# Second layer of a graph network: the addition of x on VectorE, a fused one-hot, and the norm's weights folded into the second weight

## The chip, the cores and the metric

One core of one Trainium2 chip. The metric is the device time of one execution of the kernel, in microseconds. The engines are TensorE (PE), VectorE (DVE), ScalarE (ACT), GpSimd (POOL) and SyncE (SP). Each works through its own queue of instructions in the order written; they wait for one another by semaphores. DMA transfers are issued from a queue too, and take a place in it: SP's, ScalarE's (ACTq in the profile) or GpSimd's.

## The reference

x has 50000 rows of 128 f32; src and dst are 25000 edges, sorted by dst. Two layers, in float32:

```python
h = maximum(layernorm(x), 0)
for l in range(2):
    x_i, x_j = h[dst], h[src]
    m = leaky(concat([x_i, x_j - x_i]) @ W1[l] + b1[l]) @ W2[l] + b2[l]
    h = segment_sum(m, dst, num_segments=50000)
    h = leaky((h - mean(h)) * rsqrt(var(h) + 1e-5) * g[l] + b[l])   # per row
return x + h
```

leaky(v) is v where v >= 0 and 0.01 v elsewhere.

## The kernel before

The edges go in 49 groups of 4 tiles of 128 (K = 4). As most nodes have no edge, the sums and the norm are computed per edge slot: for each slot PE sums the messages of all edges with the same dst by a matmul with a matrix of equalities (e_same). The finished rows, with the node's number in column 128 (written only at the last edge of a node), go to DRAM (b_rows, from e_rows). Then the nodes are made in 98 windows of 512 (4 x 128): 112 rows of b_rows are loaded into w_win for each 128 nodes, a one-hot matrix w_oh (node number against column 128) places them by a matmul into the bank b_p ("place", L902), and a 113th row supplies the value of a node without edges.

Both layers are software pipelines written out by hand: in step s each engine works on another group, each at its own distance. For layer 1, R1 = 4, and in step s:

- GpSimd: four indirect gathers of rows of h by src for group s+2 (L583), then the addition of x for the two windows of the step (L597), into the ring x_ring.
- PE: spreads the dst line of group s (L995), z = h1T @ w1d (L1002), place of the first window, L1013 (second bias, times edge counts, start of the bank b_e) and L1016 (four matmuls of e_yT with w2c, in f32, eight passes) for group t = s-3, sum_same for group s-1 (L922, L910), place of the second window.
- ScalarE: stores of the output for two windows (L469), first copy of the node bank to e_v (raise_nodes, L618), store of the rows (L490), four Squares with a sum each over b_e (L710), copy of e_yT (L717), square root of the variance (L720), the node number column (mark_last, L625), second L618, loads of x for two windows (L454).
- VectorE: reciprocal of the root (L862), four products e_rows = b_e * 1/root * g (L866), leaky for two windows (L856), z + x_j (L877), leaky into e_m (L882), e_same in two halves (L750), then for each of two windows w_rel = column 128 minus 512 w (L735, 4 values a partition) and w_oh = (node_iota == w_rel) (L738).
- SP: loads of lines, counts, and eight window loads a step (L531).

w2c is W2 of layer 1 with the mean of each of its rows taken off, so that what L1016 leaves in b_e already has mean zero, and only the division by the root and the weight g are left to apply. b_e is one bank: L1013 of group t waits until the rows of group t-1 have been read from it (rows_made). rooted, inv_made, rows_made, m_finished and squared are the semaphores of this exchange.

Layer 0 is alike, with eight gathers a step of 1.25 us from start to start, its own norm of the gathered rows, and the same one_hot.

The lines printed here are those of the functions that the change touches.

Of the kernel before, what the change touches and what calls it, by code (L numbers as in the profile page):

```python
# [30 lines left out]
def build(nc, x, src, dst, weights, out):  # L31
# [31 lines left out]
    with ExitStack() as ctx:  # L63
# [35 lines left out]
        part_f = over(28, [PARTS, 2, D])  # L99
        part_b = over(29, [PARTS, 2, D // 2]).bitcast(BF16)  # L100
# [8 lines left out]
        w2c = sb("w2c", [P, D])  # L109
        g_row = sb("g_row", [P, D])  # L110
# [17 lines left out]
        bias_rows = sb("bias_rows", [PARTS, 2, D], BF16)  # L128
        node_iota = sb("node_iota", [P, K, P])
        group_neg = sb("group_neg", [P, NODE_GROUPS])  # L130
# [34 lines left out]
        MASKS = 9  # L165
# [50 lines left out]
        b2_block = sb("b2_block", [K * PARTS, K, D], BF16)  # L216
# [8 lines left out]
        w_rel = sb("w_rel", [P, RW, K])  # L225
# [34 lines left out]
        rows_summed, rows_made, last_set = sem("rows_summed"), per_layer("rows_made"), sem("last_set")  # L260
# [3 lines left out]
        rel_made, oh_made = per_layer("rel_made"), per_layer("oh_made")  # L264
# [4 lines left out]
        b_y = (psum[3], psum[4])  # L269

# [222 lines left out]
        def sp_fast(sp):  # L493
# [44 lines left out]
            for s in range(-2, STEPS[0] + 1):  # L538
                if s == 4:
                    sp.wait_ge(consts_made, 1)  # L540
                    for k in range(K):
                        sp.dma_start(b2_block[k * PARTS:(k + 1) * PARTS, k, :], bias_rows[:, 1, :]).then_inc(block_out, 16)
                    sp.dma_start(w_win[W:W + 1, :, :, 0:D].rearrange("p w k d -> p (w k) d"), const_rows[0:1, 0, :].unsqueeze(1).to_broadcast([1, RW * K, D])).then_inc(const_out, 16)
# [42 lines left out]
        def pool_fast(pool):  # L586
# [4 lines left out]
            for s in range(-2, STEPS[1] + 1):  # L591
                if active(s + 2):
                    gather(pool, 1, s + 2)
                for w in windows(s - R1 - 5):
                    pool.wait_ge(nodes_made, NODE_GROUPS + w + 1)
                    pool.wait_ge(x_in[w % RQ], 16 * uses(w, RQ) + loads_of(w) - 16)
                    pool.tensor_tensor(x_ring[w % RQ], t_ring[w % RT], x_ring[w % RQ], ALU.add).then_inc(nodes_raised, 1)  # L597
# [9 lines left out]
        def scalar_fast(act):  # L607
# [87 lines left out]
            for s in range(STEPS[1] + 1):  # L695
                t, y, n, u = s - 2, s - 3, s - R1, s - R1 - 4
                for w in windows(s - R1 - 6):
                    act.wait_ge(nodes_raised, w + 1)
                    store_nodes(act, 1, w)
                for w in windows(u)[0:1]:  # L700
# [3 lines left out]
                if active(y):  # L704
# [4 lines left out]
                    for k in range(K):  # L709
                        last = nc.scalar.activation(e_yn[:, k, :], b_e[:, k, :], ACT.Square, accum_out=q_sum[:, y % 2, k:k + 1])  # L710
# [7 lines left out]
                if active(y):  # L718
# [3 lines left out]
                    mark_last(1, y).then_inc(last_set, 1)  # L722
# [5 lines left out]
        def vector_fast(dve):  # L728

            def one_hot(l, w):  # L730
                dve.wait_ge(win_in[w % RW], 64 * in_layer(l, w, RW, NODE_GROUPS))
                need(dve, placed[l], w - RH + 1)
                if l == 1 and w < RH:
                    dve.wait_ge(placed[0], NODE_GROUPS)
                nc.vector.tensor_scalar(w_rel[0:W, w % RW, :], w_win[0:W, w % RW, :, D], group_neg[0:W, w:w + 1], None,  # L735
                                        ALU.add).then_inc(rel_made[l], 1)
                dve.wait_ge(rel_made[l], w + 1)
                nc.vector.tensor_tensor(w_oh[0:W, w % RH, :, :], node_iota[0:W, :, :],  # L738
                                        w_rel[0:W, w % RW, :].unsqueeze(2).to_broadcast([W, K, P]), ALU.is_equal).then_inc(oh_made[l], 1)
# [19 lines left out]
            def derive_rows():  # L759
# [8 lines left out]
                nc.vector.tensor_copy(g_row[:, :], vecs[:, 1, 2, :])  # L768
                step(nc.vector.tensor_copy(part_f[:, :, :], vecs[0:PARTS, :, 1, :]))
# [4 lines left out]
                nc.vector.tensor_scalar(w2c[:, :], w2[1][:, :], q_inv[:, 0, 0:1], None, ALU.subtract)  # L774
                step(nc.vector.tensor_scalar(part_f[:, 1, :], part_f[:, 1, :], q_inv[0:PARTS, 0, 1:2], None, ALU.subtract))
                for p in range(PARTS):
# [80 lines left out]

            for s in range(STEPS[1]):
                n, o, u = s - R1, s - R1 - 3, s - R1 - 5
                if active(n):  # L860
                    dve.wait_ge(rooted[1], n + 1)
                    nc.vector.reciprocal(q_inv[:, n % 2, :], q_root[:, n % 2, :]).then_inc(inv_made[1], 1)  # L862
                    dve.wait_ge(inv_made[1], n + 1)
                    dve.wait_ge(last_set, n + 1)
# [432 lines left out]
```

## Time and profile before

| | |
|---|---|
| three timed runs | median 1071.1 us, from 1056.6 to 1097.2 |
| profiled execution | 1063.3 us |
| its span, first to last instruction | 1061.5 us |
| mean granted TensorE clock | 0.915 |
| busy: PE, VectorE, ScalarE, GpSimd | 870.5, 830.8, 597.6, 740.3 us |
| layer 0, layer 1 | to about 590 us, from about 630 us |

Busy time counts instructions that compute and GpSimd's gathers. DMA issues of ScalarE and SP are listed in the timeline (ACTq, SPq), but are not busy time. PE's busy time covers its pipeline, so full does not mean at its peak. A time in brackets in a timeline is idle time just before the instruction and what released it. A granted clock of 1 is 2.4 GHz, 0.5 is 1.2 GHz.

### The profile page before, as it was taken

The numbers are of one execution on the slowest core, as the hardware profiler recorded it, in microseconds if no ns is written. First come the engines' busy times: TensorE is split into PE (matmuls) and PEld (weight loads), VectorE is DVE, ScalarE is ACT, GpSimd is POOL, SyncE is SP. The second block draws the span as 40 slices with busy tenths as digits, with TensorE's granted clock in tenths as the row PEclk, the third lists the DMA queues.
The fourth block names the chain that finished last, engine by engine and source line by source line (L and its number), as shares of the span: only waits on it lengthen the run. The fifth ranks groups of instructions, "written<-read, shape, count | busy, mean of one in ns | idle before, by whom it ended". The sixth has DMA issues, their size and how long they took to land.

```text
span 1061.5 us, 21951 instructions
## 1 busy us (share of the span) xinstructions
PE 870.5 (82%) x5756; PEld 711.8 (67%) x5756; DVE 830.8 (78%) x2330; ACT 597.6 (56%) x1632; POOL 740.3 (70%) x705
## 2 busy tenths in 40 slices
PE   1577779898889889898897449988998998989864
PEld 1345567777767777777776337876777777777753
DVE  6675577788868787787866214899999999999985
ACT  0144878888868888888887211433433433433431
POOL 4877777777777777777710027788888888888544
PEclk9997989999989999999999655999999899999965
DMA  1222568877778878888865532899999999998996
GB/s 38 81 76 75 122 140 209 210 196 210 201 183 192 212 195 213 209 196 213 201 150 146 146 105 63 201 248 276 248 245 260 242 270 247 264 262 236 263 267 179
DMA packets 338395, 204.11 MB, mean 192 GB/s; under 512 B 32986, under 2 KB 322589, under 8 KB 338269
## 3 DMA queue, kind: packets, MB, share of 16 engines
q1 hardware_dynamic: 190397, 99.95, 39.5%
q10 hardware_dynamic: 129056, 64.16, 21.3%
q0 software_dynamic: 18816, 38.57, 13.4%
q8 instruction: 48, 0.79, 0.3%
q14 instruction: 78, 0.64, 0.2%
HBM read 124.92 MB, written 77.62 MB: 191 GB/s over the span
## 4 chain that ended last, share of the span: by engine, by line
POOL 60%; issue 27%; DMA 3%; SPq 3%; PE 3%; ACT 2%; DVE 1%; POOLq 0%; ACTq 0%; DVEq 0%
POOL e_x L583 32%; POOL e_x L576 17%; POOL e_x L597 6%; POOL w_out L597 4%; SPq L531 2%; POOL e_zs L597 1%; DMA b_rows<-e_rows 1%; PE psum L902 1%; DMA e_x<-in_x,src_cols 1%; DMA h_rows<-w_out 1%; DMA e_h1T<-in_dst 1%; ACT e_n L633 0%; SPq L528 0%; SPq L1032 0%; ACT w_out L613 0%
## 5 line engine op out<-in xcount | busy, mean ns | idle before, releaser
L583 POOL DMA_INDIRECT e_x<-h_rows,src_cols x196 | 211.8, 1081 | 145.9 <-DMA h_rows<-w_out 91.8
L902 PE MATMUL psum<-w_win,w_oh 113*128 113x128 f32 x1568 | 237.3, 299 | 40.1 <-ACT w_out L613 22.7
L902 PEld LDWEIGHTS psum<-w_win,w_oh 113*128 113x128 f32 x1568 | 214.5, 212 | 51.2 <-issue 27.4
L576 POOL DMA_INDIRECT e_x<-in_x,dst_idx x196 | 196.6, 1003 | 73.1 <-issue 58.8
L583 POOL DMA_INDIRECT e_x<-in_x,src_cols x196 | 201.1, 1026 | 59.8 <-issue 59.8
L618 ACT ACTIVATE e_v<-psum 128x512 f32<-128x512 f32 x98 | 58.6, 597 | 216.0 <-PE psum L902 75.8
L910 PE MATMUL psum<-e_same,e_m 128*128 128x136 f32 (+2 forms) x1168 | 178.8, 300 | 0.0
L910 PEld LDWEIGHTS psum<-e_same,e_m 128*128 128x128 f32 x1168 | 157.3, 206 | 23.8 <-issue 20.9
L738 DVE TENSOR_TENSOR w_oh<-node_iota,w_rel 112x512 f32<-112x512 f32 x196 | 143.0, 729 | 6.8
L735 DVE TENSOR_SCALAR w_rel<-w_win,group_neg 112x4 f32<-112x4 f32 x196 | 121.6, 620 | 29.6 <-DMA w_win<-b_rows 29.6
L799 DVE BATCH_NORM_STATS2 n_stats<-e_x 128x6 f32<-128x128 f32 x392 | 80.4, 278 | 51.2 <-DMA e_x<-in_x,src_cols 50.0
L633 ACT ACTIVATE e_n<-e_x,n_shift,n_inv 128x128 f32<-128x128 f32 x196 | 80.4, 489 | 0.6 <-DVE n_shift L833 0.5
L613 ACT ACTIVATE w_out<-psum 128x512 f32<-128x512 f32 x98 | 58.3, 595 | 37.6 <-DMA h_rows<-w_out 18.0
L664 ACT ACTIVATE e_yn<-psum,n_shift,n_inv 128x128 f32<-128x128 f32 x196 | 73.5, 461 | 5.6 <-DVE n_shift L833 5.6
L710 ACT ACTIVATE e_yn<-psum 128x128 f32<-128x128 f32 x196 | 51.4, 277 | 38.5 <-PE psum L1016 38.5
L969 PEld LDWEIGHTS psum<-w,e_h1T 128*128 128x128 f32 x392 | 50.9, 192 | 25.8 <-issue 20.1
L942 PE MATMUL psum<-w,e_hidT 128*128 128x128 f32 x392 | 56.7, 292 | 11.0 <-DVE e_hidT L847 11.0
L956 PE MATMUL psum<-ident,e_n 128*128 128x128 f32 x196 | 32.3, 290 | 38.0 <-ACT e_hT L643 38.0
L942 PEld LDWEIGHTS psum<-w,e_hidT 128*128 128x128 f32 x392 | 51.8, 206 | 15.1 <-issue 10.3
L1002 PE MATMUL psum<-w1d,e_h1T 128*128 128x128 f32 x392 | 61.4, 304 | 0.0
L678 ACT ACTIVATE e_v<-psum,high_b,vec_col 128x512 f32<-128x512 f32 x49 | 38.1, 777 | 40.5 <-PE psum L977 40.5
L1002 PEld LDWEIGHTS psum<-w1d,e_h1T 128*128 128x128 f32 x392 | 51.5, 205 | 13.0 <-issue 13.0
(164 smaller groups left out, 1637.2 us busy)
## 6 DMA issues: line engine op xcount, KB each, us to landing
w_win<-b_rows SPq DMA_DIRECT2D x784, 56.4 KB
h_rows<-w_out SPq DMA_DIRECT2D x98, 256.0 KB
e_line<-dst_lines SPq DMA_DIRECT2D x49, 288.0 KB
b_rows<-e_rows SPq DMA_DIRECT2D x49, 258.0 KB
b_rows<-e_rows ACTq DMA_DIRECT2D x49, 258.0 KB
e_x<-in_x ACTq DMA_DIRECT2D x49, 256.0 KB, 4.0
out<-e_x ACTq DMA_DIRECT2D x49, 256.0 KB, 4.8
w_out<-in_x ACTq DMA_DIRECT2D x36, 256.0 KB, 4.4
```

The lines of the kernel that those rows point to most:

```text
L576: pool.indirect_dma_start(e_x[:, slot, 0, k, :], None, table, bass.IndirectOffsetOnAxis(dst_idx[:, g * K + k:g * K + k + 1], 0)).then_inc( ...
L583: pool.indirect_dma_start(e_x[:, slot, 1, k, :], None, table, bass.IndirectOffsetOnAxis(src_cols[:, g * K + k:g * K + k + 1], 0)).then_inc ...
L597: pool.tensor_tensor(x_ring[w % RQ], t_ring[w % RT], x_ring[w % RQ], ALU.add).then_inc(nodes_raised, 1)
L633: last = nc.scalar.activation(e_n[:, 0, k, :], e_x[:, g1 % RX, 0, k, :], ACT.Identity, bias=n_shift[:, 4 + k:5 + k], scale=n_inv[:, 4 + k: ...
L664: last = nc.scalar.activation(e_yn[:, k, :], b_e[:, k, :], ACT.Identity, bias=n_shift[:, k:k + 1], scale=n_inv[:, k:k + 1])
L735: nc.vector.tensor_scalar(w_rel[0:W, w % RW, :], w_win[0:W, w % RW, :, D], group_neg[0:W, w:w + 1], None, ALU.add).then_inc(rel_made[l], 1)
L738: nc.vector.tensor_tensor(w_oh[0:W, w % RH, :, :], node_iota[0:W, :, :], w_rel[0:W, w % RW, :].unsqueeze(2).to_broadcast([W, K, P]), ALU.i ...
L799: of_x = nc.vector.bn_stats(n_stats[:, 4 + 4 * c + k, :], e_x[:, s % RX, c, k, :])
L902: last = nc.tensor.matmul(b_p[:, j, :], w_oh[0:W + 1, w % RH, j, :], w_win[0:W + 1, w % RW, j, 0:D], start=True, stop=True)
L910: return nc.tensor.matmul(flat(b_y[bank % 2])[:, at:at + hi - lo], e_m[:, g % RM, k, :], e_same[:, g % RM, k, lo:hi], start=False, stop=stop)
L942: last = nc.tensor.matmul(b_m[:, k, :], e_hidT[:, k * P:k * P + P], w2[0][:, :], start=True, stop=True)
L1002: last = nc.tensor.matmul(b_h[:, k, :], e_h1T[:, s, k * P:k * P + P], w1d[1][:, :], start=True, stop=True)
```

## The change

In layer 1 only, but for the one-hot, which is in both:

- The addition of x moves from GpSimd to VectorE (add_x, after e_m and before e_same of the same step).
- w_rel and its semaphore go; w_oh is one scalar_tensor_tensor, (node_iota + 512 w) == column 128.
- g no longer stands in the row product. The second weight is made twice, w2cg = [w2c, w2c * g], 256 columns. The result of a group fills two banks (b_pair), with the plain half for the Squares and the half with g for the rows. The second bias is made in both forms as well (b2_block), so L1013 becomes two matmuls of 512 columns.
- The rows are then b_pair's second half times 1/root, done by ScalarE in four Copies with a scale column, placed after the stores of the output and before the first raise_nodes of the step.

```diff
@@ -96,8 +96,8 @@
...
-        part_f = over(28, [PARTS, 2, D])
-        part_b = over(29, [PARTS, 2, D // 2]).bitcast(BF16)
+        part_f = over(28, [PARTS, 3, D])
+        part_b = h1_flat[0:PARTS, 14 * COLS + P:14 * COLS + P + 3 * D // 2].bitcast(BF16).rearrange("p (a d) -> p a d", a=3)
@@ -106,8 +106,8 @@
...
-        w2c = sb("w2c", [P, D])
-        g_row = sb("g_row", [P, D])
+        w2cg = sb("w2cg", [P, 2, D])
+        w2c = w2cg[:, 0, :]
@@ -213,7 +212,7 @@
...
-        b2_block = sb("b2_block", [K * PARTS, K, D], BF16)
+        b2_block = sb("b2_block", [K * PARTS, K, 2, D], BF16)
@@ -257,16 +255,17 @@
...
-        rows_summed, rows_made, last_set = sem("rows_summed"), per_layer("rows_made"), sem("last_set")
+        rows_summed, rows_made = sem("rows_summed"), per_layer("rows_made")
...
-        rel_made, oh_made = per_layer("rel_made"), per_layer("oh_made")
+        oh_made = per_layer("oh_made")
...
+        b_pair = (b_e, b_f)
@@ -539,7 +538,7 @@
...
-                        sp.dma_start(b2_block[k * PARTS:(k + 1) * PARTS, k, :], bias_rows[:, 1, :]).then_inc(block_out, 16)
+                        sp.dma_start(b2_block[k * PARTS:(k + 1) * PARTS, k, :, :], bias_rows[:, 1:3, :]).then_inc(block_out, 16)
@@ -591,10 +590,6 @@
...
                     gather(pool, 1, s + 2)
-                for w in windows(s - R1 - 5):
-                    pool.wait_ge(nodes_made, NODE_GROUPS + w + 1)
-                    pool.wait_ge(x_in[w % RQ], 16 * uses(w, RQ) + loads_of(w) - 16)
-                    pool.tensor_tensor(x_ring[w % RQ], t_ring[w % RT], x_ring[w % RQ], ALU.add).then_inc(nodes_raised, 1)
 
@@ -697,6 +692,12 @@
...
                     act.wait_ge(nodes_raised, w + 1)
                     store_nodes(act, 1, w)
+                if active(n):
+                    act.wait_ge(inv_made[1], n + 1)
+                    for k in range(K):
+                        last = nc.scalar.activation(e_rows[:, n % RP, k, 0:D], b_pair[k // 2][:, k % 2 * 2 + 1, :], ACT.Copy,
+                                                    scale=q_inv[:, n % 2, k:k + 1])
+                    last.then_inc(rows_made[1], 1)
                 for w in windows(u)[0:1]:
                     raise_nodes(w)
@@ -707,7 +708,7 @@
...
-                        last = nc.scalar.activation(e_yn[:, k, :], b_e[:, k, :], ACT.Square, accum_out=q_sum[:, y % 2, k:k + 1])
+                        last = nc.scalar.activation(e_yn[:, k, :], b_pair[k // 2][:, k % 2 * 2, :], ACT.Square, accum_out=q_sum[:, y % 2, k:k + 1])
@@ -719,7 +720,7 @@
...
-                    mark_last(1, y).then_inc(last_set, 1)
+                    mark_last(1, y)
@@ -732,11 +733,9 @@
...
                     dve.wait_ge(placed[0], NODE_GROUPS)
-                nc.vector.tensor_scalar(w_rel[0:W, w % RW, :], w_win[0:W, w % RW, :, D], group_neg[0:W, w:w + 1], None,
-                                        ALU.add).then_inc(rel_made[l], 1)
-                dve.wait_ge(rel_made[l], w + 1)
-                nc.vector.tensor_tensor(w_oh[0:W, w % RH, :, :], node_iota[0:W, :, :],
-                                        w_rel[0:W, w % RW, :].unsqueeze(2).to_broadcast([W, K, P]), ALU.is_equal).then_inc(oh_made[l], 1)
+                nc.vector.scalar_tensor_tensor(w_oh[0:W, w % RH, :, :], node_iota[0:W, :, :], float(w * COLS),
+                                               w_win[0:W, w % RW, :, D].unsqueeze(2).to_broadcast([W, K, P]),
+                                               ALU.add, ALU.is_equal).then_inc(oh_made[l], 1)
 
@@ -765,14 +764,15 @@
...
-                nc.vector.tensor_copy(g_row[:, :], vecs[:, 1, 2, :])
-                step(nc.vector.tensor_copy(part_f[:, :, :], vecs[0:PARTS, :, 1, :]))
+                step(nc.vector.tensor_copy(part_f[:, 0:2, :], vecs[0:PARTS, :, 1, :]))
...
-                nc.vector.tensor_scalar(w2c[:, :], w2[1][:, :], q_inv[:, 0, 0:1], None, ALU.subtract)
+                nc.vector.tensor_scalar(w2c, w2[1][:, :], q_inv[:, 0, 0:1], None, ALU.subtract)
...
+                nc.vector.tensor_tensor(w2cg[:, 1, :], w2c, vecs[:, 1, 2, :], ALU.mult)
+                step(nc.vector.tensor_tensor(part_f[:, 2, :], part_f[:, 1, :], vecs[0:PARTS, 1, 2, :], ALU.mult))
@@ -855,17 +855,17 @@
...
                 nc.vector.scalar_tensor_tensor(t_ring[w % RT], p_all, SLOPE, p_all, ALU.mult, ALU.max).then_inc(nodes_made, 1)
 
+            def add_x(w):
+                dve.wait_ge(nodes_made, NODE_GROUPS + w + 1)
+                dve.wait_ge(x_in[w % RQ], 16 * uses(w, RQ) + loads_of(w) - 16)
+                nc.vector.tensor_tensor(x_ring[w % RQ], t_ring[w % RT], x_ring[w % RQ], ALU.add).then_inc(nodes_raised, 1)
+
             for s in range(STEPS[1]):
                 n, o, u = s - R1, s - R1 - 3, s - R1 - 5
                 if active(n):
                     dve.wait_ge(rooted[1], n + 1)
+                    need(dve, rows_made[1], n - 1)
                     nc.vector.reciprocal(q_inv[:, n % 2, :], q_root[:, n % 2, :]).then_inc(inv_made[1], 1)
-                    dve.wait_ge(inv_made[1], n + 1)
-                    dve.wait_ge(last_set, n + 1)
-                    for k in range(K):
-                        last = nc.vector.scalar_tensor_tensor(e_rows[:, n % RP, k, 0:D], b_e[:, k, :], q_inv[:, n % 2, k:k + 1],
-                                                              g_row[:, :], ALU.mult, ALU.mult)
-                    last.then_inc(rows_made[1], 1)
                 for w in windows(u):
                     leaky_nodes(w)
@@ -881,6 +881,9 @@
...
                     nc.vector.scalar_tensor_tensor(e_m[:, s % RM, :, :], z_rows[:, :, :], SLOPE, z_rows[:, :, :],
                                                    ALU.mult, ALU.max).then_inc(hid_made[1], 1)
+                for w in windows(u):
+                    add_x(w)
+                if active(s):
                     same(1, s)
                 for w in windows(o):
@@ -1007,13 +1010,18 @@
...
                     if t == 0:
                         pe.wait_ge(y_normed, GROUPS)
+                        pe.wait_ge(scaled, GROUPS)
+                        pe.wait_ge(rows_made[0], GROUPS)
                     pe.wait_ge(count_in[t % RC], 16 * in_layer(1, t, RC, GROUPS))
                     if t == 0:
                         pe.wait_ge(block_out, 16 * K)
-                    nc.tensor.matmul(flat(b_e), e_count[:, t % RC, 0:P], b2_block[:, :, :].rearrange("p k d -> p (k d)"), start=True, stop=False)
+                    for h in range(2):
+                        nc.tensor.matmul(flat(b_pair[h]), e_count[:, t % RC, 0:P],
+                                         b2_block[:, 2 * h:2 * h + 2, :, :].rearrange("p k a d -> p (k a d)"), start=True, stop=False)
                     pe.wait_ge(yT_copied[1], t + 1)
                     for k in range(K):
-                        last = nc.tensor.matmul(b_e[:, k, :], e_yT[:, k * P:k * P + P], w2c[:, :], start=False, stop=(k == K - 1))
+                        last = nc.tensor.matmul(b_pair[k // 2][:, k % 2 * 2:k % 2 * 2 + 2, :].rearrange("p a d -> p (a d)"), e_yT[:, k * P:k * P + P],
+                                                w2cg[:, :, :].rearrange("p a d -> p (a d)"), start=False, stop=(k % 2 == 1))
                     last.then_inc(m_finished, 1)
                 if active(y):
...
```

## Rows read from the trace of the kernel before

**Rows 1.** Windows view: stretch, its length, busy of each engine, PEclk, DMA share, GB/s.
```profile
200.00:300.00 100.00, 91.66 (x649) 76.09 (x648) 78.59 (x282) 87.63 (x199) 76.53 (x78) 1.00 0.79 204
850.00:900.00 50.00, 45.49 (x301) 37.53 (x299) 49.13 (x92) 19.23 (x79) 43.27 (x38) 0.93 0.99 262
```

**Rows 2.** The chain of work that ended last, one step of layer 1.
```profile
802.82 1.44 POOL e_x L583
...
808.21 1.28 POOL w_out L597
809.50 1.22 POOL e_zs L597
...
810.87 1.44 POOL e_x L583
```

**Rows 3.** Timeline of VectorE, one step: start us, us, what.
```profile
806.66 0.68 DVE L877 TENSOR_TENSOR e_hidT<-psum,e_x 128x512 f32<-128x512 f32 x1
...
808.72 2.03 DVE L735 TENSOR_SCALAR w_rel<-w_win,group_neg 112x4 f32<-112x4 f32 x1
...
811.39 0.22 DVE L735 TENSOR_SCALAR w_rel<-w_win,group_neg 112x4 f32<-112x4 f32 x1
...
812.47 1.13 DVE L866 SCALAR_TENSOR_TENSOR e_rows<-psum,q_inv,g_row 128x128 f32<-128x128 f32 x4
813.51 1.28 DVE L856 SCALAR_TENSOR_TENSOR e_n<-e_v 128x512 f32<-128x512 f32 x2
```

**Rows 4.** Timeline of ScalarE and its DMA issues, the same step.
```profile
807.24 0.28 ACT L710 ACTIVATE e_yn<-psum 128x128 f32<-128x128 f32 x1 [0.41 <-PE psum L1016]
...
808.73 0.32 ACT L720 ACTIVATE q_root<-q_sum,eps_col 128x4 f32<-128x4 f32 x1
...
810.05 0.60 ACT L618 ACTIVATE e_v<-psum 128x512 f32<-128x512 f32 x1 [0.90 <-PE psum L902]
810.06 1.02 ACTq L454 DMA_DIRECT2D e_x<-in_x  x2
...
811.67 0.53 ACTq L469 DMA_DIRECT2D out<-e_zs  x1
```

**Rows 5.** Timeline of PE, the same step.
```profile
806.05 1.16 PE L1016 MATMUL psum<-w2c,e_yT 128*128 128x128 f32 x8
...
808.96 1.05 PE L902 MATMUL psum<-w_win,w_oh 113*128 113x128 f32 x8
...
811.53 1.16 PE L902 MATMUL psum<-w_win,w_oh 113*128 113x128 f32 x8
813.65 0.38 PE L1013 MATMUL psum<-b_block,e_count 12*128 12x512 bf16 x1 [0.96 <-DVE e_rows L866]
813.97 1.16 PE L1016 MATMUL psum<-w2c,e_yT 128*128 128x128 f32 x8
```

**Rows 6.** The page's costliest groups: ScalarE with column operands.
```profile
L664 ACT ACTIVATE e_yn<-psum,n_shift,n_inv 128x128 f32<-128x128 f32 x196 | 73.5, 461 | 5.6 <-DVE n_shift L833 5.6
...
L678 ACT ACTIVATE e_v<-psum,high_b,vec_col 128x512 f32<-128x512 f32 x49 | 38.1, 777 | 40.5 <-PE psum L977 40.5
```

**Rows 7.** Timeline of PE in layer 0: two matmuls of 512 columns.
```profile
302.57 1.02 PE L962 MATMUL psum<-e_hT,w 128*128 128x512 f32 x2
303.43 1.02 PE L964 MATMUL psum<-e_hT,w1d 128*128 128x512 f32 x2
```

**Rows 8.** Timeline of VectorE in the fill of layer 1.
```profile
668.27 0.69 DVE L877 TENSOR_TENSOR e_hidT<-psum,e_x 128x512 f32<-128x512 f32 x1 [0.16 <-PE psum L1002]
...
671.52 0.18 DVE L862 RECIPROCAL q_inv<-q_root 128x4 f32<-128x4 f32 x1 [1.10 <-ACT q_root L720]
...
673.03 0.69 DVE L877 TENSOR_TENSOR e_hidT<-psum,e_x 128x512 f32<-128x512 f32 x1 [0.17 <-PE psum L1002]
```

**Rows 9.** Timeline of layer 0: a gather that starts inside L822.
```profile
386.38 0.68 DVE L822 TENSOR_TENSOR e_h1T<-e_v 128x512 f32<-128x512 f32 x1
...
386.72 1.16 POOL L583 DMA_INDIRECT e_x<-in_x,src_cols  x1 [0.30 <-issue]
```

More of the change, by code:

```diff
@@ L127, in build @@
         zero_row = sb("zero_row", [1, COLS], BF16)
-        bias_rows = sb("bias_rows", [PARTS, 2, D], BF16)
+        bias_rows = sb("bias_rows", [PARTS, 3, D], BF16)
         node_iota = sb("node_iota", [P, K, P])
-        group_neg = sb("group_neg", [P, NODE_GROUPS])
         eps_col = sb("eps_col", [P, 1])
@@ L164, in build @@
         line_out = sem("line_out")
-        MASKS = 9
+        MASKS = 8
         CONSTS = 11
@@ L224, in build @@
         w_win = sb("w_win", [P, RW, K, D + 1])
-        w_rel = sb("w_rel", [P, RW, K])
         w_oh = sb("w_oh", [P, RH, K, P])
@@ L1090, in _ @@
                       allow_small_or_imprecise_dtypes=True).then_inc(masks_made, 1)
-            pool.iota(group_neg[:, :], pattern=[[-COLS, NODE_GROUPS]], base=0, channel_multiplier=0,
-                      allow_small_or_imprecise_dtypes=True).then_inc(masks_made, 1)
             pool.affine_select(out=earlier[:, :], in_=earlier[:, :], compare_op=ALU.is_gt, fill=0.0, base=0,
@@ L1144, in _ @@
             nc.vector.memset(blank[:, :], -1.0).then_inc(consts_set, 1)
-            nc.vector.memset(b2_block[:, :, :], 0.0).then_inc(consts_set, 1)
+            nc.vector.memset(b2_block[:, :, :, :], 0.0).then_inc(consts_set, 1)
             nc.vector.memset(part_weights[:, :], 1.0).then_inc(consts_set, 1)
```

## Prediction

> **What bounds the kernel now.** I read the windows view first [rows 1]. In the stretch from 200 to 300 us, which is layer 0, PE and ScalarE are the fullest; from 850 to 900, which is layer 1, VectorE is busy 49.13 of 50 us and GpSimd 43.27, ScalarE only 19.23. Busy alone does not say who holds whom, so the chain of work comes second [rows 2]: in layer 1 it never leaves GpSimd. Four gathers and two adds of x fill it from one gather at 802.82 to the same gather at 810.87: a step lasts 8.05 us. VectorE looks just as full, but its timeline [rows 3] shows a 112x4 addition, w_rel, that takes 2.03 us and ends at 810.75, when the second GpSimd add (809.50 for 1.22) ends. That addition is mostly a wait; VectorE's own work is about 6.2 us. Rows of the chain also show that the bound of layer 0 is GpSimd (gathers back to back), so work taken off VectorE there is worth nothing by itself.
>
> Third, I followed who makes the PSUM tile of L1016 ready again, because the change puts a new engine into that loop. Its members in order of time, with m for the end of L1016 (806.05 + 1.16 = 807.21) [rows 5]: four Squares on ScalarE from m + 0.03, square root at m + 1.52 [rows 4], reciprocal and the four row products on VectorE [rows 3], then L1013 and L1016 on PE for the next group [rows 5]. Now this loop has slack only because GpSimd is slower. In the fill of layer 1, before windows exist, it is the bound: VectorE waits 1.10 us for the square root, and the steps are 673.03 - 668.27 = 4.76 us [rows 8]. The sum 1.48 (PE) + 1.02 (Squares) + 0.5 (yT) + 0.32 (root) + 0.2 (reciprocal) + 1.13 (rows) gives 4.65 and so reproduces it.
>
> **The change part by part.** A step of layer 1, all at the full clock.
>
> GpSimd loses both adds (8.21 to 10.71 in the chain, 2.5 us): 8.05 - 2.5 = 5.5 us remain. It is no longer a bound.
>
> VectorE loses w_rel twice (2.03 and 0.22), and the row products (1.13 busy, 1.04 from start to start). It gains two 512-wide additions from SBUF. The nearest rows are L856 with two such operations in 1.28 and L877 with 0.68, so +1.28 (bounds 1.2 and 1.4). The fused one-hot is one pass of the kind of L856 over the same 112x512, so I leave it at L877's 0.68: zero against the old TENSOR_TENSOR (-0.05 to +0.1 each). 8.05 - 2.25 - 1.04 + 1.28 = 6.0 us. No longer a bound either.
>
> PE pays. L1016 becomes 256 columns wide: 1024 more columns over its eight passes. In layer 0, L962 streams 1024 columns of f32 and the next, L964, starts 303.43 - 302.57 = 0.86 us later [rows 7]: +0.86 (bounds: nothing if weight loads set the pace, as they nearly do at 128 columns; 1.16 if each column costs what it costs in L1016 [rows 5]). I take 0.86, measured on the same element type. The second L1013 of 512 bf16 columns: L1016 starts 0.32 after L1013 [rows 5], so 0.2 to 0.38; I take 0.25. PE: +1.11 a step. From L1013 to the end of L1016 is now 813.65 to 815.13, 1.48 us; it becomes 2.59.
>
> ScalarE gains four 128x128 Copies with a scale column. Without a column operand 512 elements take 0.60 us and a Square of 128 takes 0.28 [rows 4]; with two such operands 512 take 0.777 and 128 take 0.461 [rows 6]. Four back to back cost 0.8 at best and 1.50 at worst (four of 0.46 less their overlap); a single column operand stands between them: 1.15 us. Busy, ScalarE goes from 39% to some 50%. That looks free, and here is where I think it isn't: the program puts the Copies behind the stores of x, and those behind the loads of x, and those behind the second copy of the node bank. None of these counts as busy.
>
> Walk that chain from m. PE goes on to sum_same and the second place of the step: 808.96 + 1.05 = 810.01, m + 2.80 [rows 5]. ScalarE's second L618 waits for it and starts at 810.05. Its two loads of x take 1.02, its two stores of the output end at 811.67 + 0.53 = 812.20, m + 4.99 [rows 4]. Today nothing of the loop waits for this, as the row products are VectorE's. After the change: 4.99 + 0.05 (handing over) + 1.15 (Copies) + 0.05 + 2.59 (L1013 to L1016) = 8.83 us until the next m. VectorE's reciprocal is ready long before (m + 2). PE meanwhile has finished the first place at 811.53 + 1.16 = 812.69, m + 5.48, and waits 0.76 us for the rows; the first place, the z product and the line product are covered by ScalarE's issues. So the step goes from 8.05 to 8.83, and the freed time of GpSimd and VectorE becomes idle time.
>
> Of 49 groups some 6 fall in the fill and 43 in steps with windows. 43 x 0.78 = +33.5 us. In the fill the loop is the bound today, and it gains 1.11 of PE and 1.15 - 1.13 of rows: 6 x 1.13 = +6.8 us.
>
> **The clock.** From 850 to 900 the granted clock is 0.93 on the mean [rows 1]: PE spends about a seventh of layer 1 at 1.2 GHz. Today GpSimd sets the pace and hides this. In the new loop PE's share is 2.80 + 2.59 = 5.39 us, and 5.39/0.93 - 5.39 = 0.41 us a step, +17.6 us over 43. Bounds: zero if PE stays at 2.4 GHz, double if the new wait of 0.76 us makes it fall more often.
>
> **The rest.** The one-time row preparation has two small operations more and one less and wider copies, about 1 us of VectorE while layer 0 fills, where it waits for gathers anyway; without that cover +1. One iota less ahead of the first loads, -0.2. At the end a 512-wide add takes 0.7 in place of 1.3: -0.6. b2_block's DMAs are twice as wide, once, hidden.
>
> In layer 0 the only part is w_rel going, and w_oh moving up. A gather that starts inside a VectorE operation with two SBUF inputs is held: the gather at 386.72 started inside L822 (386.38 to 387.06) and took 1.16 where 0.94 is usual [rows 9]. Moving w_oh by 0.3 to 0.5 us may end a collision or make one: 49 times -0.2 to +0.55, so -10 to +27 us; nothing says which, I take zero.
>
> The Trainium skill (SBUF — State Buffer, Who interferes with whom) says that a VectorE instruction with two SBUF inputs contends with a GpSimd instruction that reads SBUF, and one in a 2-port mode with any, with an exclusive lock. By that rule the trace's 2.03 us for w_rel is such a wait, and the trace agrees; by it the new adds on VectorE could also hold gathers of layer 1, where 2.5 us of freed GpSimd time cover it.
>
> Sum: 33.5 + 17.6 + 6.8 - 0.6 = +57.3 us. The profiled execution took 1063.3, so 1120.6. I say **1120 us**. The three timed runs have their median at 1071.1, 8 us above the profiled one, and lie from 1056.6 to 1097.2, so the sum is worth no more than some 10 us from that alone. I take 2% as what can be told from no change.
>
> **Rivals.**
> 1. PE becomes the bound, not ScalarE's queue (the Copies go out sooner than I think, or the issues don't hold them). From one L1016 to the next PE passes 813.97 - 806.05 = 7.92 us, of which 0.96 is the wait for the rows [rows 5]: 6.96 of its own, + 1.11 is 8.07. A PE that hardly waits stays at 2.4 GHz, as from 200 to 300 us, where it is granted 1.00 [rows 1]. 43 x (8.07 - 8.05) + 6.8 - 0.6 = +7: 1070 us. At 0.93 it would be 8.7 and 1097, which is nearly the forecast. For it: the GpSimd chain really goes. Against: the order of ScalarE's instructions is fixed, each in its queue. Chance 0.24 for everything from 1050 to 1085; it decides if the Copies' loop is under some 8.1 us.
> 2. The wider columns are free on PE and the Copies too; then the gathers (5.5), VectorE (6.0) and PE's 6.96 leave the transfers, whose share is 0.99 at 262 GB/s [rows 1]: some 7.4 us a step. 43 x -0.65: 1035 us. Against: [rows 7]. Chance 0.06.
> 3. The forecast's loop, and the fused operations, which read two SBUF inputs without the short w_rel between them, hold one gather more a step in layer 0: the hold in [rows 9] was 0.22 for 0.34 us of L822 that was left, so a whole one of 0.69 costs up to 0.57, and 49 x 0.57 = +28: 1148 us. The Trainium skill (SBUF — State Buffer, Who interferes with whom) gives the rule. Chance 0.10.
>
> **How the numbers follow.** The forecast alone has 0.60, with its own range 1088 (clock free, Copies at 0.8) to 1142. Faster 0.06, same 0.24, slower 0.70. The range goes from 1064 to 1148: it leaves out rival 2 and part of 1, and the upper half of 3.
>
> **What would show it.** In layer 1 steps of 8.6 to 9.3 us; GpSimd with idle time at each step, gathers waiting for z_made; VectorE about 65% busy; w_rel gone; add_x of 0.69; L1016 taking about 2.0 for eight; PE's L1013 waiting 0.5 to 1.2 us for ScalarE's Copies; the chain of work on ScalarE's issues and PE. Wrong if L1013 waits for nothing (rival 1), or L1016 stays near 1.2 us (rival 2).

## The result

Ten timed runs of each kernel: before, a median of 1065.96 us; changed, 1135.45 us (1121.42 to 1151.5), 69.5 more. In some executions of every kernel, the two profiled ones of this section among them, the granted clock is lower and the time longer; ratios, and executions called comparable, leave these out, and medians count all. The ratio is 1.0708, with a 95% interval from 1.0631 to 1.0784: slower, by about 75 us. The profiled execution of the changed kernel took 1146.4 us, 11 above its median, so its differences from the kernel before add up to more than the timed ones (span 1144.4 against 1061.5, 82.9).

Where it went, from the starts of e_m (L882) in both timelines. For the changed kernel its row gives least, middle and longest duration in ns, then the first and the last start in us:

```profile
L882 DVE SCALAR_TENSOR_TENSOR e_m<-e_hidT x49: 691/692/693, 665.0 to 1074.9; 128x512 f32<-128x512 f32 x49
```

| stretch | before | changed | difference |
|---|---|---|---|
| start to the first e_m of layer 1 | 633.6 | 665.0 | +31.4 |
| ten steps of fill | 61.0 | 73.2 | +12.2 |
| 38 steps with windows | 304.9 | 336.7 | +31.8 |
| last e_m to the end | 62.0 | 69.5 | +7.5 |

Not all of this belongs to the change: the granted clock in the changed kernel's trace stayed at 0.50 until 707 us, 42 us into the fill, where before it rose at 660 us, 26 us into it. The first experiment below has the same layer 1 at a better clock.

The windows view of the changed kernel, beside [rows 1], first says which engines have been set free. Columns: stretch, its length, busy time of PE, PE's weight loads, VectorE, ScalarE and GpSimd, granted clock, DMA share, GB/s.

```profile
200.00:300.00 100.00, 83.17 (x579) 67.67 (x578) 68.91 (x248) 79.39 (x179) 78.37 (x72) 1.00 0.74 186
850.00:900.00 50.00, 43.54 (x285) 34.32 (x284) 33.47 (x62) 24.36 (x102) 23.02 (x23) 1.00 0.85 230
```

In layer 1 VectorE falls from 49 to 33 us of 50 and GpSimd from 43 to 23. PE, the fullest now, does not rise. In layer 0 everything but GpSimd is less busy than before: each engine waits more, and GpSimd spends the time in its gathers. The costliest groups of the page show the same (count | busy us, mean ns | idle before):

```profile
L582 POOL DMA_INDIRECT e_x<-h_rows,src_cols x196 | 199.9, 1020 | 280.7 <-DVE e_hidT L877 140.3
L582 POOL DMA_INDIRECT e_x<-in_x,src_cols x196 | 227.0, 1158 | 59.7 <-issue 55.8
...
L575 POOL DMA_INDIRECT e_x<-in_x,dst_idx x196 | 201.0, 1026 | 73.2 <-issue 56.7
...
L1023 PE MATMUL psum<-w2cg,e_yT 128*128 128x256 f32 x392 | 107.2, 421 | 0.0
...
L698 ACT ACTIVATE e_rows<-psum,q_inv 128x128 f32<-128x128 f32 x196 | 55.9, 368 | 68.1 <-issue 64.2
```

A gather of x by src takes 1158 ns on the mean, in the page of the kernel before 1026. The wide L1023 takes 421 ns a pass, a Copy 368.

The loop of one step in layer 1, ScalarE first, beside [rows 4]:

```profile
885.21 0.28 ACT L711 ACTIVATE e_yn<-psum 128x128 f32<-128x128 f32 x1 [2.13 <-PE psum L1023]
...
886.70 0.32 ACT L721 ACTIVATE q_root<-q_sum,eps_col 128x4 f32<-128x4 f32 x1
...
888.02 0.60 ACT L613 ACTIVATE e_v<-psum 128x512 f32<-128x512 f32 x1 [0.90 <-PE psum L905]
...
889.01 1.07 ACTq L468 DMA_DIRECT2D out<-e_x  x2
890.14 1.14 ACT L698 ACTIVATE e_rows<-psum,q_inv 128x128 f32<-128x128 f32 x4 [1.52 <-issue]
```

and PE, beside [rows 5]:

```profile
883.18 1.99 PE L1023 MATMUL psum<-w2cg,e_yT 128*128 128x256 f32 x8
...
886.93 1.05 PE L905 MATMUL psum<-w_win,w_oh 113*128 113x128 f32 x8
...
889.25 1.06 PE L905 MATMUL psum<-w_win,w_oh 113*128 113x128 f32 x8
891.33 0.60 PE L1019 MATMUL psum<-b_block,e_count 12*128 12x512 bf16 x2 [1.02 <-ACT e_rows L698]
891.86 1.99 PE L1023 MATMUL psum<-w2cg,e_yT 128*128 128x256 f32 x8
```

m, the end of L1023, is 883.18 + 1.99 = 885.17. The second place ends at 886.93 + 1.05 = 887.98 (m + 2.81), the second L613 starts at 888.02, the stores end at 889.01 + 1.07 = 890.08 (m + 4.91), the Copies run from 890.14 to 891.28, L1019 starts at 891.33, and the next m is 893.85: 8.68 us. 26 of the last 38 intervals between two e_m are within 0.01 of 8.68. VectorE in the same step, beside [rows 3]:

```profile
887.06 0.18 DVE L868 RECIPROCAL q_inv<-q_root 128x4 f32<-128x4 f32 x1 [1.73 <-ACT q_root L721]
...
889.46 0.69 DVE L877 TENSOR_TENSOR e_hidT<-psum,e_x 128x512 f32<-128x512 f32 x1
...
890.79 1.29 DVE L861 TENSOR_TENSOR w_out<-e_n,w_out 128x512 f32<-128x512 f32 x2
...
892.73 1.28 DVE L736 SCALAR_TENSOR_TENSOR w_oh<-node_iota,w_win 112x512 f32<-112x512 f32 x2
```

The reciprocal is done at 887.24, 2.9 us before the Copies start; what ScalarE has before them are four DMA issues. GpSimd's adds are on VectorE in 1.29 for two, w_rel is gone. And the waits from 720 to 1050 us (who waited for whom, us in total, times, longest):

```profile
POOL e_x L582 <- DVE e_hidT L877: 135.8, 37, 7.7
```

```profile
PE psum L1019 <- ACT e_rows L698: 37.8, 35, 1.9
```

GpSimd, which was the whole chain in [rows 2], idles 136 us there; PE waits for the Copies at each step.

Layer 0 is the other half. From 306 to 310 us:

```profile
306.97 2.12 POOL L582 DMA_INDIRECT e_x<-in_x,src_cols  x1 [0.30 <-issue]
306.99 1.29 DVE L736 SCALAR_TENSOR_TENSOR w_oh<-node_iota,w_win 112x512 f32<-112x512 f32 x2
...
308.19 0.75 DVE L847 SCALAR_TENSOR_TENSOR e_hidT<-psum,vec_col,e_zs 128x512 f32<-128x512 f32 x1
```

Two fused one-hots run as one stretch of 1.29 us; the gather that starts with them takes 2.12 where 0.94 is usual. From 100 to 560 us 33 of 332 gathers take over 1.5 us, in the kernel before none of 336.

### The profile page after: what moved, and what is told of

Read it like the earlier page. It is cut to its first block, busy times and chain, and to the rows that moved or that the text cites. A ratio compares the mean times of both kernels' runs of the same rounds, so it can differ in the third digit from the quotient of the medians.

```text
span 1144.4 us, 21852 instructions
## 1 busy us (share of the span) xinstructions
PE 913.4 (80%) x5805; PEld 722.5 (63%) x5805; DVE 715.3 (63%) x2037; ACT 648.9 (57%) x1828; POOL 631.2 (55%) x606
## 4 chain that ended last, share of the span: by engine, by line
PE 29%; POOL 23%; ACT 12%; issue 11%; DMA 10%; ACTq 6%; DVE 5%; SPq 3%; POOLq 0%; DVEq 0%
POOL e_x L582 14%; PE psum L1023 9%; POOL e_x L575 8%; PE psum L913 8%; DMA e_x<-in_x,src_cols 6%; PE psum L905 5%; ACT e_rows L698 4%; ACTq L468 4%; PE psum L1019 3%; ACT e_n L628 2%; ACTq L453 2%; DVE n_stats L799 2%; SPq L530 2%; DMA b_rows<-e_rows 2%; ACT e_v L613 2%
## 5 line engine op out<-in xcount | busy, mean ns | idle before, releaser
L582 POOL DMA_INDIRECT e_x<-h_rows,src_cols x196 | 199.9, 1020 | 280.7 <-DVE e_hidT L877 140.3
L582 POOL DMA_INDIRECT e_x<-in_x,src_cols x196 | 227.0, 1158 | 59.7 <-issue 55.8
L905 PE MATMUL psum<-w_win,w_oh 113*128 113x128 f32 x1568 | 226.6, 291 | 35.7 <-ACT w_out L608 21.9
L575 POOL DMA_INDIRECT e_x<-in_x,dst_idx x196 | 201.0, 1026 | 73.2 <-issue 56.7
L736 DVE SCALAR_TENSOR_TENSOR w_oh<-node_iota,w_win 112x512 f32<-112x512 f32 x196 | 126.8, 684 | 37.4 <-DMA w_win<-b_rows 37.2
L1023 PE MATMUL psum<-w2cg,e_yT 128*128 128x256 f32 x392 | 107.2, 421 | 0.0
L1023 PEld LDWEIGHTS psum<-w2cg,e_yT 128*128 128x128 f32 x392 | 76.1, 204 | 31.8 <-issue 22.3
L613 ACT ACTIVATE e_v<-psum 128x512 f32<-128x512 f32 x98 | 59.2, 604 | 64.3 <-PE psum L905 58.7
L698 ACT ACTIVATE e_rows<-psum,q_inv 128x128 f32<-128x128 f32 x196 | 55.9, 368 | 68.1 <-issue 64.2
L608 ACT ACTIVATE w_out<-psum 128x512 f32<-128x512 f32 x98 | 58.1, 593 | 36.5 <-DMA h_rows<-w_out 17.7
L868 DVE RECIPROCAL q_inv<-q_root 128x4 f32<-128x4 f32 x49 | 8.7, 178 | 103.7 <-ACT q_root L721 101.8
L1019 PE MATMUL psum<-b_block,e_count 12*128 12x512 bf16 x98 | 31.0, 397 | 45.7 <-ACT e_rows L698 45.7
L972 PE MATMUL psum<-w,e_h1T 128*128 128x128 f32 x392 | 53.9, 281 | 16.0 <-DVE e_h1T L822 16.0
```

The lines of the kernel that those rows point to most:

```text
L575: pool.indirect_dma_start(e_x[:, slot, 0, k, :], None, table, bass.IndirectOffsetOnAxis(dst_idx[:, g * K + k:g * K + k + 1], 0)).then_inc( ...
L582: pool.indirect_dma_start(e_x[:, slot, 1, k, :], None, table, bass.IndirectOffsetOnAxis(src_cols[:, g * K + k:g * K + k + 1], 0)).then_inc ...
L613: nc.scalar.activation(e_v[:, w % 2, :], flat(b_p), ACT.Copy).then_inc(nodes_sloped, 1)
L698: last = nc.scalar.activation(e_rows[:, n % RP, k, 0:D], b_pair[k // 2][:, k % 2 * 2 + 1, :], ACT.Copy, scale=q_inv[:, n % 2, k:k + 1])
L736: nc.vector.scalar_tensor_tensor(w_oh[0:W, w % RH, :, :], node_iota[0:W, :, :], float(w * COLS), w_win[0:W, w % RW, :, D].unsqueeze(2).to_ ...
L905: last = nc.tensor.matmul(b_p[:, j, :], w_oh[0:W + 1, w % RH, j, :], w_win[0:W + 1, w % RW, j, 0:D], start=True, stop=True)
```

## The experiments

Times are medians of four executions unless another number is given. The cuts of code are shortened; "first e_m" is the start of the first L882 (or its line there) of layer 1.

**The one-hot of layer 0 in two operations again.**

```diff
-    w_oh = (node_iota + w * COLS) == w_win[..., D]          # one operation
+    if l == 0: w_rel = w_win[..., D] - w * COLS; w_oh = node_iota == w_rel
```

> The changed kernel, with the one-hot of layer 0 in two operations again (w_rel, then w_oh); layer 1 stays fused. Theory A (two fused one-hots back to back are one unbroken 1.28 us of a VectorE operation with two SBUF inputs, and hold the gather that starts at that moment; w_rel between them let the gather in): first z + x_j of layer 1 comes 31 us earlier, as in the kernel before (633.6 in place of 665.0 us), no gather of layer 0 over 1.5 us; 1135 - 31 = 1104 us. Theory B (layer 0 got longer by something else: the wider row preparation, ScalarE's order, the memory): no change, 1130 to 1140 us.

Measured: 1100.1 us (ratio to the kernel before 1.0425, from 1.031 to 1.054); first e_m at 633.7; the gathers of rows by src from 100 to 560 us back to 1.013 us on the mean from 1.146. Theory A. All of the 31 us of layer 0 is the fused one-hot.

Layer 1 is that of the changed kernel, and here its 38 steps ran at a granted clock of 1.00: the fill took 62.5 us, the 38 steps 331.3, the end 67.4. Over the kernel before that is 1.5 + 26.4 + 5.4 = 33.3 us, where the table above has 51.5. The other 18 us, 10.7 of them in the fill, go with the lower clock of the changed kernel's profiled execution.

**The Copies ahead of the stores.**

```diff
 for s in range(STEPS[1] + 1):
-    stores of x + h for two windows
     wait inv_made; four Copies into e_rows
+    stores of x + h for two windows
```

> The changed kernel, with the four row Copies of ScalarE ahead of the two output stores of the same step, nothing else moved. Theory A (the loop through ScalarE's queue sets the step of layer 1: m, second place, second L613, two loads, two stores, Copies, L1019 and L1023): the two stores (1.07 us) leave the loop, 8.68 - 1.07 = 7.61, where PE itself then has nearly no wait left (8.68 - 1.03 = 7.65): steps of 7.7 us, 43 x -0.98 = -42, 1093 us. Theory B (PE's wider matmuls are the bound): no change, 1135 us. Theory C (VectorE's reciprocal or the Copies themselves): no change either, and the Copies would wait for L868.

Measured: 1089.7 us (1.028, from 1.013 to 1.042), 46 us less than the changed kernel. Most steps are 7.59 to 7.62 us. PE no longer waits. The windows view from 750 to 1000:

```profile
750.00:1000.00 250.00, 248.25 (x1599) 194.86 (x1597) 194.83 (x360) 137.96 (x556) 135.68 (x132) 1.00 1.03 268
```

PE is busy 248 of 250 us at a granted clock of 1.00. The DMA share is 1.03 as well, so the transfers are a rival for the 7.6 us; the run with narrow matmuls in this order, below, has steps of 6.54. So with the stores out of the loop the step ends at PE's own work, which the wide matmuls have made longer; rival 1 of the prediction is what comes next, at 7.6 and not 8.07 us.

**Narrow matmuls again.** The rows are made from the plain half: g is left out of layer 1's rows.

```diff
-    for h in range(2): L1019 into b_pair[h], 512 columns
-    for k in range(K): L1023, e_yT x w2cg, 256 columns
+    L1019 into b_e, 512 columns;  for k in range(K): e_yT x w2c, 128 columns
```

> The changed kernel, with L1019 and L1023 as before (one matmul of 512 bf16 columns, four of 128 columns in one bank); the rows are made from the plain half, so the norm's weight g is left out of layer 1's rows. Prices what PE pays. Theory A: L1023 back from 1.99 to 1.16 us and one L1019 of 0.22 less, so the loop loses 1.1 us: steps of 7.6 us, 49 x -1.1 = -54, 1081 us. Theory B (the wider columns ride in PE's waits, the Copies alone made the step longer): steps stay at 8.3 to 8.7, under -20 us, 1115 to 1135 us.

Measured: 1133.5 us (1.063, from 1.042 to 1.085): against the 1.0708 of the wide ones no gain can be told. The time is in the range of theory B, but not for its reason. The profiled execution took 1115, the least of the four. PE's timeline from 880 to 898 us:

```profile
880.73 0.39 PE L1018 MATMUL psum<-b_block,e_count 12*128 12x512 bf16 x1 [1.02 <-ACT e_rows L698]
...
882.45 2.71 PE L913 MATMUL psum<-e_same,e_m 128*128 128x8 f32 x12
884.95 1.71 PE L905 MATMUL psum<-w_win,w_oh 113*128 113x128 f32 x8
...
890.01 0.38 PE L1018 MATMUL psum<-b_block,e_count 12*128 12x512 bf16 x1 [1.03 <-ACT e_rows L698]
...
891.73 1.67 PE L913 MATMUL psum<-e_same,e_m 128*128 128x8 f32 x12
893.24 1.05 PE L905 MATMUL psum<-w_win,w_oh 113*128 113x128 f32 x8
...
897.64 0.39 PE L1018 MATMUL psum<-b_block,e_count 12*128 12x512 bf16 x1 [1.02 <-ACT e_rows L698]
```

From 890.01 to 897.64 a step is 7.63 us, as theory A had it (8.68 - 1.05). The step ahead of it, from 880.73 to 890.01, is 9.28: the same sum_same takes 2.71 in place of 1.67 and the place 1.71 in place of 1.05. That is the lower clock: from 883 to 886 us it is granted 0.50. The mean granted clock from 750 to 1000 us is 0.88, against 0.98 in the changed kernel. PE waits about 1.02 us a step in both, but in a shorter step, and 17 of the last 38 steps take over 9 us. The 38 steps took 323.5 us, where the same loop with wide matmuls took 331.3 at a clock of 1.00 (first experiment): 8 of a possible 40 us. The mechanism of the loop holds, and the clock took back most of what it gave.

**The same with the Copies ahead of the stores.**

> The changed kernel with the row Copies ahead of the stores and L1019 and L1023 narrow as in the kernel before; the norm's weight g is left out of layer 1's rows. With the wide matmuls and the same order a step was 7.60 us, PE never waited, and its granted clock was 1.00. Theory A (there PE's own work sets the step, and 1.1 us of it is the wide part): steps of 6.6 to 6.9 us where the clock is full; PE then waits again for the rows. Whether the mean gains as well depends on the granted clock: with it at 1.00, 43 x -0.8 = -34 against 1090, 1056 us; with it at 0.9 as in the narrow kernel with the old order, half of that or less, 1075 to 1085. Theory B (the transfers, 269 GB/s at a share over 1, set 7.6): steps stay at 7.5 to 7.6, 1090 us.

Measured: 1075.4 us (1.015, from 1.005 to 1.025), in the range foreseen for a clock of 0.9. That is 14 us less than with wide matmuls, though the two intervals overlap. Steps at full clock and without waits are 6.54 us long, of which PE is idle for none, so the wide part is 1.05 us of PE's own work and the transfers don't hold every step at 7.6. But 12 of the 38 steps take over 9 us, and all 38 took 296.2 us, against 291.7 with wide matmuls in this order: none of the 1.05 us a step arrives there. The fill took 55.1 us against 78.0; the wide kernel's clock was 0.50 up to 716 us.

Two things go with the long steps. The mean granted clock from 750 to 1000 us is 0.90 in place of 1.00. And VectorE, which in this stretch never waited for the loads of windows with the wide matmuls in this order, now does, for 34.6 us in 15 waits; here is one of them, and PE behind it (the Copies wait for the reciprocal that VectorE has behind this w_oh):

```profile
DVE w_oh L736 <- DMA w_win<-b_rows: 34.6, 15, 4.4
```

```profile
798.34 0.69 DVE L736 SCALAR_TENSOR_TENSOR w_oh<-node_iota,w_win 112x512 f32<-112x512 f32 x1 [3.25 <-DMA w_win<-b_rows]
...
800.35 0.53 PE L1018 MATMUL psum<-b_block,e_count 12*128 12x512 bf16 x1 [2.05 <-ACT e_rows L695]
```

From 801 to 807 us the clock is then 0.50. The transfers move 262 GB/s at a share of 1.04, as with the wide matmuls (268, 1.03). So late loads are a second cause of the long steps in this kernel, beside the clock; how much each takes was not separated.

**The fused one-hot alone, on the kernel before.**

```diff
-    w_rel = w_win[..., D] + group_neg; w_oh = node_iota == w_rel
+    w_oh = (node_iota + w * COLS) == w_win[..., D]
```

> The kernel before, with the fused one-hot in both layers, nothing else. Theory A: layer 0 pays for the held gathers as the changed kernel does, first z + x_j of layer 1 at 665 in place of 633.6; layer 1 keeps its 8.05 us a step, as GpSimd's chain is untouched, and w_rel's wait of 2.03 us goes to another VectorE wait: 1066 + 31 = 1097 us. Theory B (the fusion is neutral in layer 0): 1060 to 1072 us. A gain of over 10 us would mean that w_rel's wait was the bound of layer 1, not GpSimd.

Measured: 1106.5 us against 1064.6 beside it; only one of the four, at 1075.2, is comparable, so no interval can be given for the time. The trace: first e_m at 657.9, 24 us late; steps of 8.26 to 8.27 in layer 1 in place of the 8.05 expected. There the gathers from 700 to 1000 us take 1.156 us on the mean, before 1.115: four a step are 0.16 of the 0.21 us. So in the trace the fusion loses by itself, in both layers. The gathers of layer 0 (mean ns after the busy us):

```profile
L583 POOL DMA_INDIRECT e_x<-in_x,src_cols x168 | 186.2, 1109 | 51.2 <-issue 46.6 <-ACT e_n L633 4.6
L576 POOL DMA_INDIRECT e_x<-in_x,dst_idx x168 | 170.4, 1014 | 51.2 <-issue 50.0 <-DVE e_n L837 1.2
```

**L847 between the two fused one-hots of layer 0**, in the changed kernel.

```diff
-    one_hot(0, w0); one_hot(0, w1); L847
+    one_hot(0, w0); L847; one_hot(0, w1)
```

> The changed kernel, where in layer 0 VectorE's L847 (one SBUF input, one from PSUM) stands between the two fused one-hots. Theory A (a gather is held as long as operations with two SBUF inputs follow one another without a gap): no gather is held for more than 0.65 us, none takes over 1.6 us, in place of 2.13; layer 0 wins back at least two thirds of its 31 us: 1105 to 1115 us, first z + x_j at 633 to 645. Theory B (the fused operation itself is the trouble, each one): 2 holds a step, no gain, 1130 to 1140 us.

Measured: 1098.6 us, first e_m at 630.1: all of the 31 us are won back and 3.5 more, with the fused operation kept. The gathers from 100 to 560 us of the changed kernel, and under them of this one:

```profile
L582 POOL DMA_INDIRECT e_x<-in_x,src_cols x165 | 189.1, 1146 | 50.3 <-issue 46.3 <-ACT e_n L628 4.0
L575 POOL DMA_INDIRECT e_x<-in_x,dst_idx x168 | 169.6, 1010 | 51.2 <-issue 48.5 <-DVE e_n L839 2.7
```

```profile
L582 POOL DMA_INDIRECT e_x<-in_x,src_cols x168 | 165.1, 983 | 51.2 <-issue 46.7 <-ACT e_n L628 4.6
L575 POOL DMA_INDIRECT e_x<-in_x,dst_idx x168 | 163.9, 976 | 51.3 <-issue 45.8 <-DVE e_n L839 5.5
```

L847 reads one operand from SBUF and one from PSUM. With it in between, the longest gather of this stretch is 1.53 us in place of 2.25, and the mean falls to 0.98. It is not that the gathers now miss the one-hots: 60 of them start with or inside one, where 33 did, but these take 1.06 us on the mean in place of 1.88. One fused operation holds a gather by tenths; the long holds need two without a gap.

**The addition of x on VectorE, one-hot fused in layer 1 only**, on the kernel before.

```diff
-    GpSimd: x_ring = t_ring + x_ring, after the gathers
+    VectorE: the same, after e_m
```

> The kernel before with the addition of x on VectorE and the one-hot fused in layer 1 only; layer 0, the row products on VectorE, PE and ScalarE as before. Theory A (VectorE and GpSimd were freed by these two edits, and the loss came from the rows on ScalarE and the wide matmuls): layer 0 as before (first z + x_j near 633), steps of layer 1 from 8.05 to 7.1 us, VectorE's own sum (8.05 - 2.25 + 1.28), if the transfers allow it, 7.4 if not: 38 x -0.8 = -30, 1035 us. Theory B (nothing of the change frees anything, the windows' loads or the transfers hold 8 us): 1060 to 1070 us.

Measured: 1048.5 us against 1071.3 beside it; of comparable executions, three and two, 1047.8 against 1060.6. Steps are 6.91 us at full clock, as theory A had it, but 10 of the 38 take 8.3 to 11.1, and the time is 13 us over its 1035. The mean granted clock from 750 to 1000 us is 0.91, and VectorE waits 17.1 us there for the loads of windows.

**The addition of x on VectorE alone.**

> The kernel before with the addition of x on VectorE alone, w_rel and w_oh as they were in both layers. Theory A (w_rel's 2.03 us were GpSimd's add holding the port): w_rel takes 0.22 us everywhere in layer 1, VectorE's sum is 8.05 - 1.81 + 1.28 = 7.5 us a step: 38 x -0.5 = -20, 1045 us. Theory B (w_rel waited for something else): w_rel stays near 2 us, VectorE at 9.3 us a step, 1110 us.

Measured: 1047.1 us against 1071.3 beside it; of comparable executions, three and two, 1045.9 against 1060.6. Once more, with more executions:

> The kernel before with the addition of x on VectorE alone, once more and in more rounds, for an interval: 1047 us against 1071 in the first. If the gain is real: 1.5 to 3% under the kernel before, steps of 7.44 us at full clock. If it was the chip of that call: under 1%.

Measured: 1043.2 us (12 executions) against 1070.4 (17). The ratio is 0.989, from 0.984 to 0.9945, so of the 27 us between the medians only some 12 are the edit: a real gain, but less than the 1.5 to 3% expected. Steps are 7.44 us, w_rel 0.22. From 700 to 950 us, and the windows view from 750 to 950:

```profile
L731 DVE TENSOR_SCALAR w_rel<-w_win,group_neg 112x4 f32<-112x4 f32 x66 | 14.7, 222 | 0.7 <-DMA w_win<-b_rows 0.5
```

```profile
750.00:950.00 200.00, 178.27 (x1287) 147.39 (x1287) 195.71 (x455) 83.33 (x350) 117.82 (x108) 1.00 1.06 275
```

w_rel's 2.03 us [rows 3] were a wait for GpSimd's add. VectorE is the bound now (195.7 of 200 us), and the granted clock is 1.00. This is the only kernel of this study with an interval below one.

**Both mends of the changed kernel together**: Copies ahead of the stores, one-hot of layer 0 in two operations.

> The changed kernel with both mends: the row Copies ahead of the stores and the one-hot of layer 0 in two operations. If the two losses are separate places, they add up: 1135 - 35 - 45 = 1055 us, the first z + x_j of layer 1 at 633, steps of 7.6 us. Against the kernel before -1%. If they share a cause, the sum is smaller: 1075 us or more.

Measured: 1056.1 us, first e_m at 629.2, steps of 7.59. The two gains add up (35 + 46 = 81, 79 found), so the losses are separate places. The comparable executions of the kernel before beside it, only two, are at 1060.6: no gain over it that can be told (over all seven the median is 1071.3). It is 9 us more than with the addition alone, measured beside it.

**The addition of x, the fused one-hot in both layers, L847 in between.**

> The kernel before with the addition of x on VectorE, the fused one-hot in both layers, and L847 between the two one-hots of layer 0; rows on VectorE with g, narrow matmuls. What the runs so far point to as the best. Theory: layer 0 a few us shorter than with two operations (first z + x_j at 629 to 633), steps of layer 1 of 6.9 us at full clock, some of 8.5 to 9.5 where it falls; 1040 to 1048 us, 2% to 3% under the kernel before. If the second one-hot behind L847 delays the places of layer 0: 1055 us.

Measured, with six executions: 1056.9 us (0.994, from 0.984 to 1.004): no gain that can be told, and over the 1040 to 1048 expected. Steps of 6.91 us at full clock, but a mean granted clock of 0.86 from 750 to 950 us, with steps of 8 to 11, and 18.5 us of VectorE's waits for the loads of windows from 750 to 1000. A VectorE that is 0.5 us faster a step made the kernel no faster.

## Why the prediction held, and where its steps missed

The forecast was 1120 us in a range from 1064 to 1148; 1135 is inside. Its main step, the loop through ScalarE's queue, is shown: 8.83 us forecast, 8.68 measured, and it goes away when the stores leave it. The terms:

- *Steps with windows, +0.78 each*: measured 8.68 - 8.05 = 0.63. The Copies took 1.14 from 890.14 (forecast 1.15), L1019 to the end of L1023 2.52 (2.59), m to the end of the stores 4.91 (4.99). Each part is within 0.1.
- *The clock, +17.6 us*: wrong in its place. The forecast carried the 0.93 of before over into every step with windows. The changed kernel had 0.98 from 750 to 1050 us: 38 steps took 336.7 us, 38 x 8.68 is 329.8, so at most 6.9 us went to the clock. In the first experiment, with the same layer 1, they took 331.3 at 1.00. The 18 us by which its profiled execution lies above that experiment's layer 1, most of them in the fill, come near the term by chance.
- *The fill, +6.8 us*: +12.2, of which 10.7 go with the clock of that execution (two of its steps ran at 1.2 GHz and took 10.8 each); 1.5 in the first experiment. *The end, -0.6 us*: +7.5, and 5.4 in the first experiment. I took the last four groups as steps of 8.05 us. Before, they ran shorter, as GpSimd had no gathers left: from the last e_m to the last reciprocal 23.0 us (999.5 to 1022.5), changed 34.5 (1074.9 to 1109.4). The loop costs more there.
- *Layer 0, taken as zero*: +31.4 us, the term that missed. The contention was a rival at 0.10. It named the missing w_rel, but priced the hold by a single L822 as ending with one operation, up to 0.57 us, once a step. The runs show that the hold goes on through both one-hots, 1.28 long, and cost the gather at 306.97 1.18 us; 33 gathers took over 1.5 us from 100 to 560 us. In the page of the profile the gathers of layer 0 are busy 227.0 + 201.0 us, 30 more than before (201.1 by src, and 196.6 of L576): nearly the whole difference. The rival's sum, +28, came near it with a hold half as long, but one in every step. The rows at hand hinted at it: [rows 3] show the two w_rel apart, at 808.72 and 811.39, with room for a one-hot between.
- *Width of the matmuls, +0.86*: measured 1.99 - 1.16 = 0.83, and the second L1019 0.22.
- *Rival 1*, PE at 8.07: PE's own work turned out 7.60, as the 6.96 held small waits that I hadn't taken off; with narrow matmuls and the Copies first it is 6.54. In [rows 5] the second place starts 1.24 us after L1002, which starts at 810.29, where in that kernel it is 1.00, and takes 1.16 in place of 1.05.

So the sum was near for partly wrong reasons, and its nearness is in part luck: two errors of opposite sign. For layer 1 it had 57 us, where the trace has 12.2 + 31.8 + 7.5 = 51.5, or 33.3 in the first experiment; the timed ratio with layer 0 mended, 1.0425, is about 45. For layer 0 it had nothing, where the trace has 31.4. The upper end of the range, 1148, was the price of the held gathers.

The Trainium skill (SBUF — State Buffer, Who interferes with whom) says that a VectorE instruction with two SBUF inputs contends with a GpSimd instruction that reads SBUF. The trace agrees: the gather at 306.97 took 2.12 us beside two such operations, and none took over 1.53 where L847, with one SBUF input, stood between them. The same section infers that tensor_tensor does not stall a DMA of GpSimd, as it takes only the read side of the shared ports and writing descriptors needs the write side; here L822, a tensor_tensor, held a gather for 0.22 [rows 9]. This gather also reads its indices from SBUF, which the first rule covers, and no run tells the two apart.

## What to carry to other kernels

When work moves to an engine that looks half idle, write out what its queue holds between the event that releases the new work and the work itself, DMA issues included: 2.1 us of issues stood in the loop and in no busy time, and taking two stores out of it won 46 us. Fusing can join two long operations that another engine needed to slip in between (31 us, or nothing with L847 in its place). Time the edits of a change singly: here the first of them gained 1.1% alone, and the whole lost 7%.

## What was not expected of the hardware

- A faster loop can come with a lower clock of TensorE. With PE waiting 1.02 us in each step the mean granted clock was 0.98 and 1.00 at steps of 8.68 us (the changed kernel, and the first experiment) and 0.88 at steps of 7.63; with no wait at all (Copies ahead of the stores, 7.60) it was 1.00. But a shorter step with waits is not enough: with the addition alone, steps are 7.44 us, PE waits in each for rows (17.7 us in 32 waits from 750 to 1000 us) and for e_same (8.1 in 30), and the clock was 1.00 from 750 to 950. What exactly lets it fall wasn't tried.
- Removing 1.05 us of matmuls a step won 8 of a possible 40 us over 38 steps in one order, and nothing in the other, where late loads of windows came on top.
